# One block for three stages, with 26 of the last 32 routing tiles handled inside attention

## What was changed

All three stages become programs of one block; the barriers between them are gone, attention's first load waits for the scatters by their semaphores, and the first half step's semaphores are cleared by GpSimd inside attention's first block. The second half step routes in two groups, 26 tiles by steps ("choose", "count", "place", "hot", "list_tokens", "list_rows", "rows") placed in attention's last block, and 6 tiles after it. Its VectorE and TensorE programs are generators that attention advances step by step. SyncE loads the expert weights of the second half step, ring buffer 0 among them, as soon as the last block's gated product is done. In the first half step the input's loads are issued first, PE runs 36 small fillers while they are under way, and the rows are listed once, for all 32 tiles, instead of in two groups. In attention PE runs 30 and then 12 fillers around the wait for the first load. The core of the diff:

```diff
 TURN_IN = (range(0, 2), range(2, 5), range(5, ST))
-ROUTES = (((0, NT // 2), (NT // 2, NT)), ((0, NT),))
+EARLY = NT - 6
+LIVE = 4576
+ROUTES = (((0, NT // 2), (NT // 2, NT)), ((0, EARLY), (EARLY, NT)))
+ROWS = (((0, NT),), ((0, EARLY), (EARLY, NT)))
...
+    (-1, "mix_split", 0), (-1, "up", 0), (-1, "up", 1), (-2, "out_norm", 1), (-1, "gelu", 0), (-1, "gelu", 1),
+    (-1, "split", 0), (-1, "split", 1), (-1, "up", 2), (-1, "up", 3), (-1, "gelu", 2), (-1, "split", 2),
+    (-1, "gelu", 3), (-1, "split", 3), (-1, "count", 0), (-1, "mix_stats", 1), (-1, "place", 0),
+    (-2, "next_turn", 1), (-1, "down", 0), (-1, "mix_norm", 1), (-1, "mix_turn", 1), (-1, "out_stats", 0),
+    (-1, "mix_split", 1), (-2, "logits", 1), (-1, "out_norm", 0), (-1, "up", 4), (-1, "up", 5), (-1, "gelu", 4),
+    (-1, "gelu", 5), (-1, "split", 4), (-1, "next_turn", 0), (-1, "split", 5), (-1, "hot", 0), (-1, "up", 6),
+    (-1, "up", 7), (-1, "gelu", 6), (-1, "logits", 0), (-1, "split", 6), (-1, "down", 1), (-1, "list_tokens", 0),
+    (-1, "list_rows", 0), (-1, "gelu", 7), (-1, "split", 7), (-1, "rows", 0), (-1, "out_stats", 1),
+    (-1, "out_norm", 1), (-1, "next_turn", 1), (-1, "logits", 1),
 )
 
...
 
-        expert_half_step(nc, 0, xf, x_mid, xf, (ln1_s, ln1_b, b1), bank, cst, ring0, gate_w, gate_b, ew1, eb1,
-                         ew2, eb2, dense, dense_src)
-        attention(nc, x_mid, z_mid, outf, bank, cst, dense, ring0, ew1, ew2, w1, b2, ln1_b, ln2_s, ln2_b)
-        expert_half_step(nc, 1, outf, outf, None, None, bank, cst, ring0, gate_w, gate_b, ew1, eb1, ew2, eb2, None,
-                         None)
-
-
-def expert_half_step(nc, turn, src, dst, copy_from, norms, bank, cst, ring0, gate_w, gate_b, ew1, eb1, ew2, eb2,
+        sems, sems_first = ctx.enter_context(Semaphores(nc)), Semaphores(nc)
+        block = ctx.enter_context(nc.Block())
+        first = expert_half(nc, 0, sems_first, xf, x_mid, xf, (ln1_s, ln1_b, b1), bank, cst, ring0, gate_w, gate_b, ew1,
+                            eb1, ew2, eb2, dense, dense_src)
+        block.sync(first.sync)
+        block.gpsimd(first.gpsimd)
+        block.scalar(first.scalar)
+
+        @block.vector
+        def _(v):
+            for _ in first.vector(v):
+                pass
+
+        @block.tensor
+        def _(pe):
+            for _ in first.tensor(pe):
+                pass
+
+        def second():
+            return expert_half(nc, 1, sems, outf, outf, None, None, bank, cst, ring0, gate_w, gate_b, ew1, eb1, ew2,
+                               eb2, None, None)
+
+        attention(nc, x_mid, z_mid, outf, bank, cst, dense, ring0, ew1, ew2, w1, b2, ln1_b, ln2_s, ln2_b, block, sems,
+                  sems_first, first.scattered, second)
+
+
+def expert_half(nc, turn, sems, src, dst, copy_from, norms, bank, cst, ring0, gate_w, gate_b, ew1, eb1, ew2, eb2,
                      dense, dense_src):
 
...
@@ -433,28 +483,27 @@
             return xc[n % RB][:].rearrange("p a b -> p (a b)")[:, 0:shape[1] * shape[2]].rearrange(
                 "p (k n) -> p k n", k=shape[1])
 
-        @block.sync
-        def _(sp):
+        def sync_program(sp):
             if first:
 
-                sp.dma_start(cst["gate_w"][:], gate_w.rearrange("(k p) e -> p k e", p=P)).then_inc(gp_in, 16)
-                sp.dma_start(cst["gate_b"][:], gate_b.partition_broadcast(P)).then_inc(gp_in, 16)
-                sp.dma_start(cst["eb"][:], eb1.rearrange("e (m p) -> (e m) p", p=P)).then_inc(gp_in, 16)
-                sp.dma_start(cst["eb2r"][:], eb2.rearrange("e (m p) -> (e m) p", p=P)).then_inc(gp_in, 16)
                 ln1_s, ln1_b, b1 = norms
-
                 for n in range(NB):
                     if n >= RB:
                         sp.wait_ge(tp_ready, KD * (n - RB + 1))
                         sp.wait_ge(var_ready, n - RB + 1)
                     sp.dma_start(xc[n % RB][:], src[n * BT:(n + 1) * BT, :].rearrange("(j p) d -> p j d", p=P)).then_inc(
                         x_in[n % RB], 16)
+                    if n == 1:
+                        sp.dma_start(cst["gate_w"][:], gate_w.rearrange("(k p) e -> p k e", p=P)).then_inc(gp_in, 16)
+                        sp.dma_start(cst["gate_b"][:], gate_b.partition_broadcast(P)).then_inc(gp_in, 16)
+                        sp.dma_start(cst["eb"][:], eb1.rearrange("e (m p) -> (e m) p", p=P)).then_inc(gp_in, 16)
+                        sp.dma_start(cst["eb2r"][:], eb2.rearrange("e (m p) -> (e m) p", p=P)).then_inc(gp_in, 16)
...
                 s = e % GE
                 if e >= GE:
                     sp.wait_ge(down_ready, KD * (e - GE + 1))
...
+                nc.gpsimd.memset(cst["ones_h"][:], 1.0).then_inc(ones_made, 1)
+                own.link(nc.gpsimd.memset(cst["ident"][:], 0.0))
+                nc.gpsimd.affine_select(out=cst["ident"][:], in_=cst["ident"][:], compare_op=ALU.not_equal,
+                                        fill=1.0, base=0, pattern=[[-1, P]], channel_multiplier=1).then_inc(ident_made, 1)
                 own.step(nc.gpsimd.memset(cst["before_m1"][:], -1.0))
                 own.step(nc.gpsimd.memset(cst["ones"][:], 1.0))
...
                 own.step(nc.gpsimd.memset(cst["eps_ln"][:], LN_EPS))
                 own.step(nc.gpsimd.memset(cst["minus_half"][:], -0.5))
...
                     own.step(nc.gpsimd.memset(t[:, :, 0:1], 0.0))
+                own.after()
+                nc.gpsimd.memset(warm[:, 0:1], 0.5).then_inc(made, 1)
+                put(cst["iota_p"][:], [[1, P], [0, CT]])
                 own.after()
...
-                    V.tensor_tensor(hot[:, t // CT, :, :], cst["iota_p"][:],
-                                    row_f[:, t:t + CT].unsqueeze(1).to_broadcast([P, P, CT]),
+
+            def make_hot(b, ts):
+
+                if first:
+                    v.wait_ge(made, 2)
+                for g in groups(ts):
+                    n = g[1] - g[0]
+                    V.tensor_tensor(hot_group(g), cst["iota_p"][:, :, 0:n],
+                                    row_f[:, g[0]:g[1]].unsqueeze(1).to_broadcast([P, P, n]),
                                     ALU.is_equal).then_inc(hot_ready, 1)
+
+            def make_rows(ts):
+
+                for g in groups(ts):
+                    val_parts(val_row, g, slice(0, 6)).then_inc(row_val, 1)
+
+            def list_ids():
+
+                v.wait_ge(list_ready, 1)
+                own.link(V.reduce_sum(ids[:], tok_bank[:, 0:2 * ST].rearrange("p (v a) -> p a v", a=ST), AX))
+                V.tensor_copy(idx_g[:], ids[:]).then_inc(idx_ready, 1)
...
@@ -650,30 +704,49 @@
                 three_parts([part[:, :, 6 + k] for k in range(3)], prob[:], [r[:] for r in grest])
                 val_parts(val_gate, (0, NT), slice(6, 9)).then_inc(gate_val, 1)
 
-            last = len(routes) - 1
             if first:
-                v.wait_ge(gate_ready, 1)
-                for n in range(NB - 1):
+                row_stats(0)
+                v.wait_ge(made, 1)
+                v.wait_ge(bt_ready, 1)
+                own.step(V.tensor_copy(cst["b1t"][:], bank[4][:, 0:NE * KF]))
+                V.tensor_copy(cst["b2t"][:], bank[4][:, NE * KF:NE * (KF + KD)]).then_inc(bt_done, 1)
+                v.wait_ge(sum_ready, 1)
+                zeros = NB // 2 * NE - NE
+                own.link(V.scalar_tensor_tensor(cst["gate_c"][:], bank[5][:, 0:NE].unsqueeze(1).to_broadcast([P, KD, NE]),
+                                                -1.0 / D, cst["gate_w"][:], ALU.mult, ALU.add))
+                V.tensor_copy(gate_wide[:, :, zeros:zeros + NE], cst["gate_c"][:]).then_inc(gate_ready, 1)
+                for n in range(1, NB):
                     row_stats(n)
                 row_logits(0, routes[0])
                 choose(0, routes[0])
-                row_stats(NB - 1)
-            for b, ts in enumerate(routes):
-                if first and b:
-                    row_logits(b, ts)
-                if not first or b:
-                    choose(b, ts)
-                place(b, ts)
-                row_split(ts)
-                if b == last:
-                    v.wait_ge(list_ready, 1)
-                    own.link(V.reduce_sum(ids[:], bank[2][:, 0:2 * ST].rearrange("p (v a) -> p a v", a=ST), AX))
-                    V.tensor_copy(idx_g[:], ids[:]).then_inc(idx_ready, 1)
-                for t in range(*ts, CT):
-                    val_parts(val_row, (t, t + CT), slice(0, 6)).then_inc(row_val, 1)
+            else:
+                choose(0, routes[0])
+                yield
+            place(0, routes[0])
+            yield
+            make_hot(0, routes[0])
+            yield
+            if routes[0] in rows:
+                row_split(routes[0])
+                make_rows(routes[0])
+            yield
+            if first:
+                row_logits(1, routes[1])
+            choose(1, routes[1])
+            place(1, routes[1])
...
+                pe.wait_ge(gp_in, 64)
```

(128 more changed lines are left out.)

159 lines of the change are left out of this document (71 added, 88 removed).

## The computation

```python
x = x + 0.5 * _L0_ffn_ref(_layernorm(x), gate_w, gate_b, w1, b1, w2, b2)
x = x + _L0_attn_ref(_layernorm(x), Wq, Wk, Wv, Wa, Wg, Wo, ...)
x = x + 0.5 * _L0_ffn_ref(_layernorm(x), gate_w, gate_b, w1, b1, w2, b2)

# _L0_ffn_ref: 8 experts, at most 160 rows each
logits = tokens @ gate_w + gate_b
probs = softmax(logits); expert_idx = argmax(probs); mask1 = one_hot(expert_idx, 8)
pos = sum(cumsum(mask1, axis=0) * mask1, axis=-1) - 1        # place in the expert's list
keep = pos < 160                                             # later rows get nothing
out[row] = probs[expert] * (gelu(row @ w1[e] + b1[e]) @ w2[e] + b2[e])   # kept rows only
# _L0_attn_ref: q, k, v, a, g = x @ W*;  h = scan of (a, k*v) along the sequence;
# y = LN(real((q*h * silu(g)) @ Wo) + x);  out = LN(gelu(y @ W1 + b1) @ W2 + b2 + y)
```

## The kernel as it stood

| what | before |
|---|---|
| median of 3 runs | 735.71 us |
| profiled execution, its own time | 737.4 us |
| its span | 735.6 us |
| PE busy | 638.0 us (87%) |
| DVE busy | 472.7 us (64%) |
| ACT busy | 453.5 us (62%) |
| POOL busy | 194.8 us (26%) |
| DMA, mean over the span | 101 GB/s |

### One profiled run, no edit

How to read it: one execution, slowest core, us unless ns; L and a number is a source line. 1 busy time by engine, 2 the same in 40 slices (tenths; PEclk the granted TensorE clock), 3 DMA queues, 4 the chain that set the end, 5 groups by cost and what they waited for, 6 DMA issues and landing times. The chain is left out here.

```text
span 735.6 us, 11483 instructions
## 1 busy us (share of the span) xinstructions
PE 638.0 (87%) x4252; PEld 566.3 (77%) x4252; DVE 472.7 (64%) x1037; ACT 453.5 (62%) x814; POOL 194.8 (26%) x289
## 2 busy tenths in 40 slices
PE   6989899456879899999999899999985995989995
PEld 3458899335668889889899798898885895479994
DVE  5664500135697989989989989988899453630001
ACT  3325334037779889898898898897896251144440
POOL 6141001221013123334234226214242221230112
PEclk9999999859879999999999999999997898899999
DMA  6939891050101201202220221011011130915720
GB/s 203 341 125 389 273 333 43 32 180 29 57 30 58 73 1 45 72 6 68 72 66 11 69 72 44 29 44 44 1 44 43 41 133 18 359 53 170 253 79 25
DMA packets 48816, 74.07 MB, mean 101 GB/s; under 512 B 4614, under 2 KB 40539, under 8 KB 48696
## 3 DMA queue, kind: packets, MB, share of 16 engines
q1 hardware_dynamic: 44408, 59.84, 24.6%
q0 software_dynamic: 4352, 13.49, 5.2%
HBM read 62.45 MB, written 15.20 MB: 106 GB/s over the span
## 5 line engine op out<-in xcount | busy, mean ns | idle before, releaser
L1520 PE MATMUL bank<-zt_h,w_in_h 128*128 128x512 f32 x192 | 81.1, 423 | 14.4 <-DVE qg L1207 6.1
L903 PE MATMUL bank<-xdt,ring 128*128 128x160 f32 x512 | 75.8, 308 | 5.3 <-DMA ring<-in_L_ffn_w 4.3
L1520 PE MATMUL bank<-yt_h,w_h 128*128 128x256 f32 x256 | 74.3, 290 | 6.9 <-DVE yt_l L1317 5.9
L903 PEld LDWEIGHTS bank<-xdt,ring 128*128 128x128 f32 x512 | 73.4, 197 | 6.0 <-DMA ring<-in_L_ffn_w 4.5
L1521 PE MATMUL bank<-zt_l,w_in_h 128*128 128x512 f32 x192 | 77.0, 401 | 0.0
L711 DVE SCALAR_TENSOR_TENSOR xo<-bank,gate,xg 128x256 f32<-128x256 f32 x20 | 9.2, 481 | 105.5 <-PE bank L930 105.5
L1522 PE MATMUL bank<-zt_h,w_in_l 128*128 128x512 f32 x192 | 76.8, 400 | 0.0
L1520 PE MATMUL bank<-w_h,ht_h 128*128 128x256 f32 x256 | 74.2, 290 | 0.0
L916 PE MATMUL bank<-hid,ring 128*128 128x160 f32 x512 | 72.8, 300 | 1.5 <-DVE idx_s L695 0.7
L1521 PE MATMUL bank<-w_l,ht_h 128*128 128x256 f32 x256 | 72.2, 282 | 0.0
L1522 PE MATMUL bank<-w_h,ht_l 128*128 128x256 f32 x256 | 72.2, 282 | 0.0
(11 more groups left out here) (238 smaller groups left out, 1599.8 us busy)
## 6 DMA issues: line engine op xcount, KB each, us to landing
ring<-in_L_ffn_w SPq DMA_DIRECT2D x32, 1024.0 KB, 8.9
xc<-in_L_attn_x SPq DMA_DIRECT2D x8, 512.0 KB, 4.4
zb<-x_mid SPq DMA_DIRECT2D x8, 512.0 KB, 4.5
z_mid<-zb POOLq DMA_DIRECT2D x8, 512.0 KB, 3.4
zr<-z_mid SPq DMA_DIRECT2D x16, 256.0 KB, 2.8
xr<-x_mid SPq DMA_DIRECT2D x16, 256.0 KB, 3.6
out<-xq POOLq DMA_DIRECT2D x16, 256.0 KB, 4.2
xc<-in_L_attn_W SPq DMA_DIRECT2D x4, 512.0 KB, 8.4
```

Source lines behind the costliest of these rows:

```text
L903: ins = T.matmul(bank[b][:, 0:CAP], w1_of(s)[:, k, m * P:(m + 1) * P], xdt[:, k, e * CAP:(e + 1) * CAP], start=k == 0, stop=k == KD - 1)
L1520: T.matmul(out, left[0], right[0], start=start, stop=False)
```

## Expected

The prediction took chains of short dependent steps where three stages meet to set the time, the TensorE-bound middle being untouched. Savings of 11, 3.5 and 3.5 us summed to 18, giving 717.5 us, range 708 to 727.

## On the chip

The edit saved 1.7% of the run time.

| what | after |
|---|---|
| median of 4 runs | 724.01 us (723.01 to 726.66) |
| kernel before, beside it on the same chip | 736.07 us (median of 4: 735.6 to 736.42, and one of 1278.68) |
| ratio after to before | 0.9833, 95% interval 0.9812 to 0.9854 |
| profiled execution, its own time | 726.66 us |
| its span | 725.0 us |

The kernel became faster by 12.1 us, 1.7%. The forecast was 717.5 us, a gain of 18, with a range of 708 to 727; the outcome held likeliest, faster by over 2% (0.70), did not come.

The account below looks back on a forecast made before the run.

Parts of the forecast that it names:

- Attention into the second half: From attention's last logits to the first expert matmul: 13 us saved, less 2 lost in the last block, net 11 us.
- Barriers: Between attention's last logits (620.32 us) and the first routing step (623.97): dropping the barriers saves 3.3 us.
- From the first routing step to the cast of the token list: Behind attention: with 26 of 32 tiles routed early, 13.6 us shrinks to about 6, saving 7.6 us.
- From the cast to the first expert matmul: Second half's start: gathers no longer share the queues with expert weights, saving 2 of 8.8 us.
- Work moved into the last block: Attention's last block: early routing adds about 10 us of VectorE work, most fitting into waits; 2 us lost.
- The strongest way to the other side: Attention's last block: early routing and 8 MB of weights delay it, its tail grows some 20 us; 739 us total.
- First half into attention: From last scatter to attention's first load, 4.8 us: 2.5 us saved, plus 1 for a warmer clock that fillers may eat.
- The start: First half's start: input loads ahead of four small ones, and a shorter rows' list, together save about 3.5 us.

## Afterwards

### Why the gain was 12 us and not 18

The kernel went from 736.07 to 724.01 us, ratio 0.9833 (0.9812 to 0.9854), inside the forecast's range of 708 to 727 us. The main cause is the boundary between attention and the second expert half. From the last logits to the last scatter it took 109.59 us and takes 98.53, 11.1 us less; the profiled span as a whole shrank by 10.6, so in these two profiles everything else together gave slightly less than nothing. In five more kernels that leave the routing and the weights of this boundary as the change has them, the stretch took 97.8 to 99.1 us. Three things made it:

- Early routing: with 4 tiles routed early instead of 26 the kernel took 731.23 us, and that stretch was 4.6 us longer.
- Early weights: with the later experts' weights held until attention was done it took 729.75 us, and the stretch was 3.1 us longer.
- No barrier: the wait between the last logits and the first routing step fell from 3.29 to 0.03 us. This share is read from the traces; no run put that barrier back alone.

They add up to 11.0 us, though each was read in its own way and shares need not add.

Point by point against the forecast of 717.5 us:

**Attention into the second half, forecast 13 less 2.** Mechanism right in the main, sizes near. Barriers 3.3 forecast, 3.3 measured. From the first routing step to the cast of the token list 7.6 forecast (13.6 to 6), 6.5 measured (13.63 to 7.12). The forecast put all of it down to early routing; with 28 tiles left for this stretch it took 10.17 us, so early routing of 22 tiles accounts for 3.1 of it, and no run separates the rest. The rows show that filler has a part in it: before, thirty filler matmuls kept the token list's matmuls until 635.18 us, though what they read was there at 633.55; now the count's matmuls start 1.2 us (620.24 to 621.43) and the token list's 0.9 us (624.06 to 624.92) behind what they read, both behind filler. So not all of the 7.12 us that are left is the fixed cost of short steps that the forecast reckoned with. From the cast to the first expert matmul 2 forecast, 1.8 measured. Work moved into the last block: 2 forecast, 1.1 measured (a lead of 3.1 us at the last block's first sum of mixer output and input, near 570 us, is 2.0 at the last logits); with 4 tiles routed early that stretch was 1.0 us shorter. Net 10.0 against 11, after 0.5 lost again in the first expert.

**The strongest way to the other side, 739 us by a delayed last block, did not come.** VectorE did take the routing, and the weights did come in there, but from that sum to the last logits it took 47.69 us, whether the weights came early or late, against 46.70 us with 4 tiles routed early and 46.56 before.

**First half into attention, forecast 3.5.** Measured 3.4 in this profile, up to the same sum near 570 us, and in part by luck. From the last scatter to the first load 5.75 us became 2.41; with the first half in a block of its own again it was 4.67, so 2.3 us of this are the barrier. The 42 fillers held the first transposes back, as the forecast feared: they start 3.3 us after ScalarE began to normalize their rows (150.48 to 153.75 us), before 0.7 us after it. In exchange there was the clock: over 156 to 162 us the granted clock went from 0.50 (1.2 GHz) to 1.00 (2.4 GHz), and a projection matmul from 0.63 to 0.39 us. The Trainium skill's page "TensorE: Matmul & The Clock Gate" has, in its Part 1 on the HAM clock gate, that the gate has just these two states and that the monitor sets them by how busy the array was; the traces agree, with TensorE idle over 143 to 154 us before and at 0.50 behind it. But the same fillers did not always keep the clock. In this profile and two others it held, and from the last scatter to that sum it took 430.8 to 431.2 us. In four others, with the same boundary, it fell to 0.50 again at the first projections, and that stretch took 433.5 to 434.0 us, against 434.2 before: there the term is 0.1 to 0.7 us. What decides between the two is open.

**The start, forecast 3.5. This is the step that fell short: at the first gather it had brought 1.7 us, and in this profile nothing by the end of the first half** (last scatter at 139.59 before, 139.84 after). The forecast took the earlier input loads and the shorter list as time off the path. Two things stood in the way:

- The input was not what the first stage waited for alone. The first transposes came 2.5 us earlier (5.01 us), but then TensorE waited for the small loads, which the change had moved behind the first input loads (7.34 us), and then ran at a granted clock of 0.58 over 9 to 13 us, where it had been 1.00. The third lot of transposes came at 13.33 us, where it had been 13.27. That those loads can set this stage shows in the run that issued them from ScalarE: the matmul that needs them came 3.1 us later, and the first half ended 3.0 us later than in the kernel after.
- The 1.7 us that were left at the first gather (43.62 instead of 45.28 us) come from behind that third lot, where the rows are now listed once; no run varied that alone. They were gone behind the first expert, whose first layer took 9.7 us instead of 4.4, with ScalarE waiting for late marks (those that tell it that a result is there) and the clock at 0.53 behind it. From the first gather to the third expert's first layer it took 33.7 us, before 25.6. In exchange a wait of 4.3 us for weights at 93 us was gone, with 1.8 us of a layer at a lower clock behind it. Late marks stand there with the old start, with two blocks and with the old addresses as well; their cause is open.

How much the new start is worth is not settled. Five more profiles with it have the last scatter at 136.1 to 138.5 us, so the 139.84 above is the latest of six; with the old start put back it stood at 138.43. At 570 us, where the first boundary's part is in it too, those five (one of them with the barrier there put back) are 1.5 to 2.9 us ahead of the kernel before, the kernel after 3.1 and the one with the old start 4.1, where the forecast has 7.0 for both terms. In the times, the old start took 727.34 us, 3.3 more than the kernel after and so all that was forecast, but the intervals overlap (0.9842 to 0.9945 and 0.9812 to 0.9854), and its executions spread from 724.83 to 731.88 us.

**Not in the forecast: the end.** From the last scatter's issue to the end 5.69 us became 8.15. The forecast counted the barriers that the change takes away between the stages, and not that the semaphores which they cleared have to be cleared somewhere. One block clears attention's list and the second half's together at the end. With attention's list cleared earlier, under the second half's experts, the stretch was 4.89 us; the median, 724.23 us, is too wide to show it.

Of the 7.4 us by which the profiled span fell short of the 18, the start accounts for 3.8, the end for 2.5 and the second boundary for 1.0; 0.1 is the first boundary. In other profiles of this start the share of the start is smaller and that of the first boundary larger.

### What to carry to other kernels

A chain of short dependent steps behind the last tile is best cut by doing it early for all tiles but the last few: here 26 instead of 4 of 32 tiles moved into a block that had room, at a cost of 1.0 us there, and took 4.6 off the stretch behind it. Where a stage waits for several loads, moving one of them forward pays only as far as the next one; look for the load that lands last before reordering. A barrier that is removed leaves its clearing behind, so ask where that goes, and put it under work that is bound by another engine. And where one stage's length differs by up to 3.7 us between profiles, as the first half's does here, a gain of that size in it needs more than one profile on each side.

### What the runs showed of the hardware

- Small loads issued by ScalarE landed later than the same loads in SyncE's queue between the input's: the matmul that needs them started at 10.45 us instead of 7.34, though they were issued earlier. A queue of their own did not bring them ahead of the input's transfers. The Trainium skill's page "DMA: Bandwidth & Descriptors" states in "Issuing engines are not separate DMA queues" that transfers started by different engines end up on the same DMA engines and interleave, and that a second issuer saves only the time of the issue. The trace agrees: an issue one microsecond earlier, and no earlier landing.
- While the first expert began (mean DMA share 1.02 over 50 to 60 us), ScalarE waited up to 3.15 us for the marks of results, and TensorE's bursts came apart. Before, with a share of 0.96 over the same stretch, no such wait stood there, and none over 57 to 68 us at 1.14, so a high share does not make them alone. All seven variants of the change had some of it, of different size (single waits of 1.0 to 3.2 us, the kernel after with them), and none of what was varied takes it away.
- 42 filler matmuls behind a boundary kept the projections at the 2.4 GHz level (0.39 instead of 0.63 us each) in three of eight kernels, for a delay of the transposes of 2.5 us; in the other five the granted clock fell to 0.50 again at the first projections.
